# Turning the inputs of a selective scan on TensorE: token-major scaling, decays in SBUF and transposing accumulation

### What is the reference?

```python
    x = _silu(conv(rmsnorm(resid) @ in_w.T) + conv_b)      # (4, 1024, 256)
    delta = softplus(x @ Wd1.T @ Wd2_w.T + Wd2_b)
    Bm = x @ WB.T                                          # 16 columns a token
    Cm = x @ WC.T
    def step(h, inp):                                      # h: (4, 256, 16)
        x_l, d_l, B_l, C_l = inp
        A_bar = jnp.exp(d_l[:, :, None] * A)
        h = A_bar * h + (d_l * x_l)[:, :, None] * B_l[:, None, :]
        y_l = jnp.einsum('ben,bn->be', h, C_l)
        return (h, y_l)
    ...
    y = (y + x * W_D) * silu(skip)
    return resid + y @ out_w.T
```

### Which lines change?

For every state of both groups the input dx times B is now made token-major: dx and B of a group are turned once ("dxT", "BT"), POOL (and ACT for four states of group 1) scales by B as a scalar per partition, and PE turns the result back into PSUM, by a transpose, or, for the states in DIAGONAL, by a product of dxT with the scaled identity. Gathers and scans read the input from PSUM. The decays of group 1 go to two buffers in SBUF. The spread rows of B, their copies and DVE's four row products are gone. POOL makes seven of the products with C instead of five. Twelve of the sixteen products are summed token-major, by transposes that accumulate in PSUM; that sum is copied and turned back once. One product of the attention becomes a transpose. The lists of steps of all engines are new. Of the diff, the removed parts of functions that are printed above are left out:

```diff
--- before.py
+++ after.py
-DECAYS = 3
-SUMMED = (0, 3, 6, 9)
-SPREAD = (2, 5, 8, 11, 13, 15)
-PRODUCTS = tuple(n for n in range(N) if n not in SUMMED + SPREAD)
-POWERS = tuple(n for n in range(N) if n not in SUMMED)
-ROWED = tuple(n for n in range(N) if n not in SPREAD)
-ON_POOL = (1, 4, 7, 10, 13)
+RING = 3
+SCALED_ON_ACT = ((), (1, 5, 9, 13))
+DIAGONAL = ((0, 1, 2, 3, 5, 6, 7, 9, 10, 11, 13, 14, 15), (2, 3, 6, 7, 10, 14))
+ON_POOL = (1, 3, 5, 7, 9, 11, 13)
 ON_VECTOR = tuple(n for n in range(N) if n not in ON_POOL)
 ADDED = tuple(sorted(range(N), key=lambda n: n + (1.5 if n in ON_POOL else 0)))
+TURNED = ADDED[:12]
 GATED = (0, 1)
...
+        ('input', 0, 14), ('input', 0, 15), ('input', 1, 0), ('skip',), ('input', 1, 1), ('C', 0), ('C', 1),
+        ('input', 1, 2), ('C', 2), ('add', 0), ('input', 1, 3), ('add', 2), ('C', 3), ('input', 1, 4), ('add', 1),
+        ('C', 4), ('input', 1, 5), ('C', 5), ('input', 1, 6), ('add', 4), ('C', 6), ('input', 1, 7), ('C', 7),
+        ('input', 1, 8), ('add', 3), ('add', 6), ('C', 8), ('C', 9), ('input', 1, 9), ('add', 5), ('input', 1, 10),
+        ('input', 1, 11), ('C', 10), ('C', 11), ('add', 8), ('input', 1, 12), ('add', 7), ('C', 12), ('add', 10),
+        ('C', 13), ('input', 1, 13), ('add', 9), ('C', 14), ('C', 15), ('add', 12), ('input', 1, 14),
+        ('turned_sum', 1), ('turned_sum', 0), ('add', 11), ('input', 1, 15), ('add', 14), ('add', 13), ('add', 15),
...
+        ('split', 1, 7), ('decay', 12), ('decay', 13), ('scale', 1, 13), ('C', 11), ('decay', 14), ('C', 13),
+        ('skip',), ('turned_sum', 0), ('turned_sum', 1), ('split', 1, 8), ('decay', 15), ('deviation', 2, 0, 0),
...
-        S_PREP, S_B, S_C, S_SUM = ((2, 0), (3, 5)), (0, 2), (1, 4), (6, 7)
-        S_SKIP, S_DEC, S_POWER = S_B, S_PREP[1], S_SUM
+        S_PREP, S_C, S_TURNED, S_Y = ((2, 0), (3, 5)), (1, 4), (6, 7), (0, 2)
+        S_IN = ((S_PREP[0], S_C), (S_PREP[1], S_PREP[1]))
+        S_BT = (S_PREP[0][1], S_TURNED[0])
...
+            def scale_input(g, n):
+                kk = N * g + n
+                pool.wait_ge(MAM["dxT_copied"], 2 * g + 2)
+                pool.wait_ge(MAM["BT_copied"], g + 1)
+                if due(kk - RING + 1):
+                    pool.wait_ge(MAM["input_turned"], 2 * (kk - RING + 1))
+                if n in DIAGONAL[g]:
+                    r = pool.tensor_tensor(diagonals(g, n), ident[:, :].rearrange("p (o t) -> p o t", o=1)
+                                           .to_broadcast([P, GT, P]),
+                                           BT[:, g, :, n:n + 1].to_broadcast([P, GT, P]), ALU.mult)
                 else:
+                    r = pool.tensor_tensor(scaled_slot(g, n).rearrange("p t h c -> p t (h c)"),
...
+                    if due(n - RING + 1):
+                        act.wait_ge(MAM["half_gathered"], 2 * (n - RING) + h + 1)
+                    act.activation(mpow[:, n % RING, h, :], mlate[:, h, 1:GW + 1], ACT.Exp, scale=aneg[:, h, n:n + 1])\
                        .then_inc(MAM["power_ready"], 1)
...
+                    if due(n - 1):
+                        act.wait_ge(MAM["half_scanned"], 2 * (n - 2) + h + 1)
+                    act.activation(mdecay[:, n % 2, h, :], mdl[:, 1, h, :], ACT.Exp, scale=aneg[:, h, n:n + 1])\
+                       .then_inc(MAM["decay_ready"], 1)
+            def scale_input(g, n):
+                kk = N * g + n
+                act.wait_ge(MAM["dxT_copied"], 2 * g + 2)
+                act.wait_ge(MAM["BT_copied"], g + 1)
+                if due(kk - RING + 1):
+                    act.wait_ge(MAM["input_turned"], 2 * (kk - RING + 1))
+                for t in range(GT):
+                    if n in DIAGONAL[g]:
+                        r = act.activation(diagonals(g, n)[:, t], ident[:, :], ACT.Copy, scale=BT[:, g, t, n:n + 1])
                     else:
...
+                        r = act.activation(scaled_slot(g, n)[:, t], dxT[:, g, t], ACT.Copy, scale=BT[:, g, t, n:n + 1])
+                r.then_inc(MAM["act_scaled"], 1)
+
+            def copy_sum_turned(u):
+                act.wait_ge(MAM["state_added"], len(TURNED))
+                act.activation(y_turned[:, 2 * u:2 * u + 2], bank(S_TURNED[u]).rearrange("p (t h c) -> p t h c", t=2, h=2),
+                               ACT.Copy).then_inc(MAM["sum_copied"], 1)
+
...
+                    dve.wait_ge(MAM["power_ready"], 2 * n + h + 1)
+                    dve.wait_ge(MAM["input_turned"], 2 * n + h + 1)
+                    power = mpow[:, n % RING, h, :]
+                    dve.scalar_tensor_tensor(power, bank(S_IN[0][n % 2][h]), 1.0, power, ALU.mult, ALU.mult,
...
+                    dve.wait_ge(MAM["input_turned"], 2 * (N + n) + h + 1)
                     dve.wait_ge(MAM["decay_ready"], 2 * n + h + 1)
-                    dve.tensor_tensor_scan(mh[:, n % 3, h, :], bank(S_DEC[h]), mdB[:, kk % 3, h, :],
+                    dve.tensor_tensor_scan(mh[:, n % 3, h, :], mdecay[:, n % 2, h, :], bank(S_IN[1][n % 2][h]),
...
-                mm(o, ao[:, q, :], ident[:, :], start=(i == 0), stop=True).then_inc(ATT["o_transposed"], 1)
+                mm(o, ao[:, q, :], ident[:, :], start=(i == 0), stop=True, is_transpose=True).then_inc(ATT["o_transposed"], 1)
...
+            def turn(dst, src, start):
+                return mm(dst, src, ident[:, :], start=start, stop=True, is_transpose=True, skip_group_check=True)
             def add_state(n):
                 pe.wait_ge(*weighed(n))
                 if n == ADDED[0]:
+                    pe.wait_ge(F[0]["weighted_ready"], GROUPS * PAIRS)
+                    pe.wait_ge(F[0]["yT_copied"], GROUPS)
+                    pe.wait_ge(MAM["BT_copied"], GROUPS)
+                    for t in range(GT):
+                        for h in range(2):
+                            c = t % 2 * 2 + h
+                            mm(PS[:, S_TURNED[t // 2], c * P:c * P + P], mxs[:, h, t * P:t * P + P], diag[:, h, :],
+                               start=(c == 0), stop=True, skip_group_check=True)
+                if n in TURNED:
+                    for t in range(GT):
+                        for h in range(2):
+                            c = t % 2 * 2 + h
+                            r = turn(PS[:, S_TURNED[t // 2], c * P:c * P + P],
+                                     mP[:, weighed_slot(n), h, t * P:t * P + P], False)
+                    r.then_inc(MAM["state_added"], 1)
+                elif n < N - 1:
                     for h in range(2):
+                        r = mm(bank(S_Y[h]), ident[:, :], mP[:, weighed_slot(n), h, :], start=False,
+                               stop=(h == 1 and n == ADDED[-2]), skip_group_check=True)
                     r.then_inc(MAM["state_added"], 1)
                 else:
+                    mm(bank(S_Y[0]), ident[:, :], mP[:, weighed_slot(n), 0, :], start=False, stop=True,
+                       skip_group_check=True).then_inc(MAM["state_added"], 1)
+            def turn_sum(h):
+                pe.wait_ge(MAM["skip_silu_ready"], 2)
+                for t in range(GT):
+                    if t % 2 == 0:
+                        pe.wait_ge(MAM["sum_copied"], t // 2 + 1)
+                    turn(PS[:, S_Y[h], t * P:t * P + P], y_turned[:, t, h, :], t == 0)
+            def turn_B(g):
+                pe.wait_ge(MAM["bc_part_ready"], g + 1)
+                if g == 0:
+                    pe.wait_ge(MAM["delta_ready"], 1)
                 else:
+                    pe.wait_ge(F[0]["weighted_ready"], GROUPS * PAIRS)
                 for t in range(GT):
+                    r = mm(PS[:, S_BT[g], t * N:t * N + N], mparts[:, g, t * P:t * P + P], pickr[:, 0:N],
                            start=True, stop=True)
                 r.then_inc(MAM["B_turned"], 1)
+            def turn_dx(g, u):
+                pe.wait_ge(MAM["delta_ready"], 2 * g + 2)
+                pe.wait_ge(MAM["delta_x_ready"], 2 * g + 2)
+                if g == 0:
+                    pe.wait_ge(MAM["BT_copied"], 1)
+                for t in range(2 * u, 2 * u + 2):
+                    for h in range(2):
+                        r = pe.transpose(PS[:, S_PREP[g][u], (t % 2 * 2 + h) * P:(t % 2 * 2 + h + 1) * P],
+                                         mdx[:, g, h, t * P:t * P + P], ident[:, :])
+                r.then_inc(MAM["dx_turned"], 1)
+            def turn_input(g, n):
+                pe.wait_ge(*input_scaled(g, n))
+                if g == 0 and n == 1:
                     pe.wait_ge(F[0]["product_ready"], GROUPS * BLK0)
                     pe.wait_ge(ys_ok[MOE0], GROUPS)
                 for h in range(2):
+                    if g == 0 and n >= 2:
+                        pe.wait_ge(MAM["half_gathered"], 2 * (n - 2) + h + 1)
+                    elif g == 1 and n >= 1:
+                        pe.wait_ge(MAM["half_scanned"], 2 * (n - 1) + h + 1)
                     for t in range(GT):
+                        to = PS[:, S_IN[g][n % 2][h], t * P:t * P + P]
+                        if n in DIAGONAL[g]:
```

(88 more changed lines are left out.)

377 lines of the change are left out of this document (136 added, 241 removed), and 16 rows, old and new, of the table ORDER.

### What does the profiler show before the change?

How to read it: one execution, slowest core, us unless ns; L and a number is a source line. 1 busy time by engine, 2 the same in 40 slices (tenths; PEclk the granted TensorE clock), 3 DMA queues, 4 the chain that set the end, 5 groups by cost and what they waited for, 6 DMA issues and landing times.

```text
span 265.2 us, 3456 instructions; the slowest of 8 cores (261.0 to 265.2 us)
## 1 busy us (share of the span) xinstructions
PE 234.7 (89%) x912; PEld 140.7 (53%) x912; DVE 205.1 (77%) x458; ACT 167.6 (63%) x362; POOL 155.8 (59%) x155
## 2 busy tenths in 40 slices
PE   6989979989999999889785876778998999999991
PEld 2346646765577544555562433344464765677750
DVE  4548797996988769778889999998977766545654
ACT  3266449655564476889999687665746444757632
POOL 4376658241115002578468999999942003899992
PEclk9999999999999999999997699979999999999997
DMA  4980000000000001600000000000000002333101
GB/s 104 254 235 3 2 2 1 0 2 1 0 0 0 1 2 24 244 2 0 0 0 0 4 1 0 0 0 0 0 2 1 0 1 89 91 90 89 30 0 40
DMA packets 6472, 8.74 MB, mean 33 GB/s; under 512 B 2163, under 2 KB 5043, under 8 KB 6454
## 3 DMA queue, kind: packets, MB, share of 16 engines
q1 hardware_dynamic: 6454, 8.53, 11.2%
HBM read 8.27 MB, written 0.26 MB: 32 GB/s over the span
## 4 chain that ended last, share of the span: by engine, by line
PE 56%; DVE 14%; ACT 12%; issue 8%; POOL 6%; DMA 2%; SPq 1%; POOLq 0%; DVEq 0%; ACTq 0%
PE PS L1626 8%; DVE mh L1408 7%; PE PS L1541 7%; PE PS L1545 6%; PE PS L1542 6%; PE PS L1735 6%; ACT mpow L997 4%; PE PS L1476 4%; POOL routed_parts L732 3%; PE PS L1603 2%; DVE mP L1419 2%; PE PS L1465 2%; ACT L756 2%; POOL akv L651 1%; PE PS L1523 1%
## 5 line engine op out<-in xcount | busy, mean ns | idle before, releaser
L1408 DVE TENSOR_TENSOR_SCAN mh<-PS,entry,mdB 128x512 f32<-128x512 f32 x32 | 38.7, 1265 | 0.8 <-ACT PS L1009 0.8
L704 POOL TENSOR_TENSOR mdB<-mdx,ys 128x1024 f32<-128x1024 f32 x16 | 37.4, 2363 | 2.0 <-DVE mdx L1358 1.4
L1321 DVE TENSOR_TENSOR hidden<-PS,silu 128x512 f32<-128x512 f32 x40 | 26.9, 684 | 14.6 <-ACT silu L886 9.4
L1541 PE MATMUL PS<-z,wsplit 128*128 128x512 f32 x80 | 36.3, 454 | 0.1
L1330 DVE TENSOR_TENSOR hidden<-PS,hidden 128x512 f32<-128x512 f32 x38 | 25.6, 686 | 9.0 <-PE PS L1603 8.6
L1725 PE MATMUL PS<-mparts,pickr 128*128 128x512 f32 x42 | 21.2, 573 | 12.7 <-ACT ys L1028 4.8
L886 ACT ACTIVATE silu<-PS 128x512 f32<-128x512 f32 x40 | 22.9, 591 | 14.7 <-PE PS L1545 14.6
L1542 PE MATMUL PS<-z,wsplit 128*128 128x512 f32 x80 | 31.6, 395 | 0.0
L1545 PE MATMUL PS<-z,wsplit 128*128 128x512 f32 x80 | 31.6, 395 | 0.0
L1735 PE MATMUL PS<-mP,ident 128*128 128x512 f32 x60 | 28.1, 609 | 0.0
L1009 ACT ACTIVATE PS<-mdl,aneg 128x512 f32<-128x512 f32 x32 | 21.9, 690 | 9.7 <-DVE mh L1408 9.7
(11 more groups left out here) (207 smaller groups left out, 523.2 us busy)
## 6 DMA issues: line engine op xcount, KB each, us to landing
raw<-in_wm SPq DMA_DIRECT2D x10, 576.0 KB, 6.2
wtaps<-in_taps_wide SPq DMA_DIRECT2D x1, 512.0 KB, 4.3
X<-in_x SPq DMA_DIRECT2D x1, 256.0 KB, 5.0
out_x<-X SPq DMA_DIRECT2D x2, 128.0 KB, 1.9
X<-in_x SPq DMA_DIRECT2D x1, 192.0 KB, 3.8
wqkv<-in_wqkv SPq DMA_DIRECT2D x1, 192.0 KB, 2.8
raw<-in_wm SPq DMA_DIRECT2D x1, 192.0 KB, 2.4
wskip<-in_wskip SPq DMA_DIRECT2D x1, 128.0 KB, 5.8
```

Of the source, the lines that this page charges most:

```text
L704: pool.tensor_tensor(mdB[:, kk % 3], mdx[:, 1], mBs[n % 2].rearrange("p (o t) -> p o t", o=1).to_broadcast([P, 2, GW]), ALU.mult).then_inc ...
L1321: dve.tensor_tensor(buf["hidden"][:, kk % HIDDEN, :], bank(M_UP[kk % 2]), buf["silu"][:, kk % 2, :], ALU.mult)\
L1408: dve.tensor_tensor_scan(mh[:, n % 3, h, :], bank(S_DEC[h]), mdB[:, kk % 3, h, :], entry[:, h, n:n + 1], ALU.mult, ALU.add).then_inc(MAM[" ...
L1541: mm(dst, w[0], x[:, 0], start=start, stop=False)
```

### What were the times without the change?

| | before |
| --- | --- |
| three runs | 267.65, 278.4, 281.71 us |
| profiled execution, slowest core | 265.2 us (all cores 261.0 to 265.2) |
| PE busy | 234.7 us (89%) |
| DVE busy | 205.1 us (77%) |
| ACT busy | 167.6 us (63%) |
| POOL busy | 155.8 us (59%) |
| gathers on DVE | 110.1 to 142.6 us |
| first scan to last product of a scan | 142.6 to 194.4 us |

### What was predicted before the run?

DVE was taken to set the pace, with PE taking over the gather stage at no gain. 1.4 us in the scan stage and 1 to 2 us elsewhere made about -3 us of 267.65: 265 us, range 260 to 277.

### Faster or slower?

Run time went up by 1.4%.

The changed kernel is slower: ratio 1.0141 of the time before, 95% interval 1.0119 to 1.0163. Its two comparable runs took 271.14 and 271.42 us, those before 267.46 and 267.65 us. (Some runs of either kernel took 278 to 286 us with a lower granted clock on some cores; the ratios leave them out.)

The account below looks back on a forecast made before the run.

Parts of the forecast that it names:

- The gather stage becomes bound by PE, and the first scan starts where it did.: Gather stage: PE takes over as the limit from DVE, so no gain is expected before the first scan.
- 36 us of PE: Gather stage: some 28 us for group 0's inputs plus 8 to 9 us for preparing group 1.
- a head start of 3 us: Gather stage, 32.4 us before: PE's work for it can begin only some 3 us earlier.
- the preparation of group 1: Gather stage: PE work, 8 to 9 us, that must fit between the inputs of group 0.
- If DVE stayed the limit everywhere, 7 to 8 us.: Scan and gather stages: the gain from work removed from DVE if DVE alone set the pace.
- the 4.9 us of row products: Gather stage: four row products removed from DVE, 4.9 us, with 1.4 us of waiting before them.
- 2.4 us of products less 1 us for waits: Scan stage: two C products leave DVE, 2.4 us; 1 us taken back for PE's order and ACT's queue; 1.4 us left.
- The forecast's way to the other side: Scan stage: PE's single-bank waits, 0.4 us on each of 16 states, end at 271 us; slower by over 2% had 0.16.
- 1 to 2 us elsewhere: Outside the scan stage: gain of 1 to 2 us from earlier weight splits and the attention's single-record transposes.

### Why was the prediction wrong?

The forecast was 265 us, 3 us less than before, and the kernel came out at 271.3 us, 1.4% slower. That time lies in the stated range; the direction was wrong, though within 2%, the likeliest of the three outcomes.

The main cause: in the gather stage, from the transposes of the second group's norm to the first scan, PE now has the inputs of nearly all sixteen states of group 0 to make, most as products with a diagonal at 1.8 us each. PE was busy 32.1 of 32.1 us there, on every core; before it was 24.2 of 29.3 us. The stage grew by 2.8 us of the 3.7 us lost. Two runs show that PE's load does this: the kernel before, given 8.9 us more of the same products and nothing else, took 5.1 us longer in this stage (34.4 us); and moving one input of 1.78 us from ahead of the norm into the stage of the changed kernel lengthened it by 1.8 us on the cores that kept their clock.

Taking load away gives little back, since a second path lies right behind: the first input of group 1 now goes through copies on ACT, a scaling on POOL and transposes on PE. With 5.5 us less for PE the stage was 1.0 us shorter, and with ACT's copies for group 1 moved ahead as well, 1.8 us. In that last kernel the chain to the first scan still ends in this way: from the end of ACT's copy of B at 142.7 us through POOL's 1.91 us and PE's 1.67 us to the scan at 146.17 us. No run took the way itself out, so that the last 1 us is its doing is read from the trace alone.

Point by point:

- "The gather stage becomes bound by PE, and the first scan starts where it did." The first half held. The second was the step that failed. The forecast set 36 us of PE against 32.4 us and a head start of 3 us. Counted on the slowest core, from the first input of group 0 to the first scan, PE was busy 39.9 us. The inputs of group 0 took 26.7 us, where the forecast had 28, but the preparation of group 1 took 12.3 us (6.9 of them the convolution), where it had 8 to 9, and group 1's first input 0.9 us more. The waits were put at nothing and took 2.8 us: of the 11.09 us ahead of the norm's transposes PE waited 1.32 us for ACT to read the bank of the first mixture's result, 1.17 us for a gather that DVE did only behind its steps of the norm, and 0.32 us for the norm itself. That makes 42.7 us. In the kernel before, the time from the same point, 0.5 us behind the sum's transposes, to the first scan was 38.4 us. So the first scan came 4.3 us later on the slowest cores of the two kernels (4.1 us by the medians).
- The norm itself wasn't in the forecast. From the sum's transposes to its own it took 10.9 in place of 9.6 us. POOL now splits weights and makes a diagonal in the midst of it. On half of the cores the first of DVE's four updates of X took 0.78 us beside the split and the second 1.13 us beside the diagonal, in place of 0.34 us. The updates in the changed kernel, with POOL's two steps, and those before:

```profile
109.37 2.36 DVE L1136 SCALAR_TENSOR_TENSOR X<-ys,rsy,X 128x128 f32<-128x128 f32 x4 [0.60 <-ACT ys L894]
...
110.08 1.13 DVE L1136 SCALAR_TENSOR_TENSOR X<-ys,rsy,X 128x128 f32<-128x128 f32 x1
...
109.27 0.73 POOL L719 TENSOR_TENSOR wsplit<-raw,wsplit 128x256 fp32r<-128x256 f32 x1 [0.57 <-ACT wsplit L826]
109.96 1.10 POOL L693 TENSOR_TENSOR scaled<-ident,BT 128x512 f32<-128x512 f32 x1
```

```profile
107.50 1.14 DVE L1143 SCALAR_TENSOR_TENSOR X<-ys,rsy,X 128x128 f32<-128x128 f32 x4 [1.56 <-ACT ys L901]
```

  The Trainium skill, "SBUF — State Buffer", section "SBUF: two separate sides", says that a DVE operation with two SBUF inputs and a GpSimd operation that reads SBUF exclude each other for a whole instruction, whoever starts first. By that rule the second update waits for the end of the diagonal at 111.06 us, and the trace agrees: it ends at 111.21 us. On the other four cores the updates ran at their normal length, but the diagonal came later and POOL's own steps of the norm waited behind it. Moving this diagonal behind the norm won 0.6 us of the 1.3; the weight split stayed. With dx and B of group 0 turned later the stretch became 12.4 us, since POOL then made its first three diagonals later, right ahead of its steps of the norm.
- "If DVE stayed the limit everywhere, 7 to 8 us." The forecast used this only as an upper bound and didn't put the 4.9 us of row products into its sum. In the gather stage DVE wasn't the limit even before: it was busy 24.3 of 29.3 us, ACT 28.2. With three of the four row products cut to almost nothing in the kernel before, ACT's copy of the first delta product came at the same 19.78 us behind the norm. Up to there the row products were worth nothing; behind it PE's clock fell in that run, and their worth stays open.
- The scan stage was to gain 1.4 us, 2.4 us of products less 1 us for waits. DVE's work there did fall, by 1.7 us (from 50.64 us on a typical core before to 48.92), but it idled 2.2 us of 51.15, where that core before idled 0.2 of 50.82. Its waits for the scans in the changed kernel (us in total, times, longest):

```profile
DVE mh L1382 <- PE PS L1776: 1.4, 2, 0.7
DVE mh L1382 <- ACT mdecay L990: 0.3, 1, 0.3
DVE mh L1382 <- PE PS L1778: 0.2, 1, 0.2
```

  The stage took 50.4 us against 50.1. With six cheaper inputs for PE in this stage it was 50.0 us by the median, and 49.2 us on the one core whose clock stayed at 1.00. So at least 1.2 us of the idle time came from PE's load; the rest wasn't taken apart.
- The forecast's way to the other side ended at 271 us, the time that was measured, but by another way: PE's waits for single banks in the scan stage, 0.4 us on each of 16 states. They added up to 1.6 us there, and the stage grew by only 0.3 us. That the numbers agree is luck.
- 1 to 2 us elsewhere: 0.75 us came behind the scans. What came ahead of the sum's transposes can't be told, as that part differs by up to 3.7 us between cores.

### What carries over to other kernels?

Before moving work to an engine because the one beside it is "the limit", take each stage by itself and list the busy time of all engines against its length: here ACT, at 96%, was fuller than DVE, at 83%, and PE, at 83% too, had 5 us to spare where it was given 8. Take what the engine already does in the stage from its rows: the preparation of group 1 was put at 8 to 9 us and took 12.3. A head start counts only if nothing in the lists of steps makes the engine wait during it. And an order that inserts a long operation of POOL into a short chain of DVE, ACT and POOL steps pays for it even where POOL is idle on average.
